# Interference stage of a quantum-style recommendation tower: real parts summed on VectorE, inverse magnitudes by a Newton step

## The diff under test

The product of the common term with the identity is kept for the imaginary sum alone; the real part is summed on VectorE from PSUM and `kept` straight into `z_t`. ScalarE evacuates and squares only the imaginary half from PSUM, and squares the real half from `z_t`. In place of root and reciprocal, ScalarE takes y = exp(-0.5 ln m - ln 4) and 32 y², and VectorE makes one Newton step, (m·32y² - 6)·y, in two fused instructions; the sign that comes out is common to all phasors and drops out of their products. All four phasors are made on VectorE, which leaves GpSimd the plane sums. The squares for the norm write to PSUM banks 6 and 7 in place of `sqr`.

```diff
@@ ScalarE
-                act.activation(z_t[par][:, n, :, :], ps[:, bank:bank + 2, :], ACT.Identity).then_inc(z_evac, 1)
+                act.activation(z_t[par][:, n, 1, :], ps[:, bank + 1, :], ACT.Identity).then_inc(z_evac, 1)
                 if not (now and t == 0 and n < 2):
-                    act.wait_ge(m_step, t * N + n - 1)
-                if n == 1 and not (now and t < 2):
-                    act.wait_ge(nrm_sq, t - 1)
-                act.activation(sqr[:, n % 2, :, :], ps[:, bank:bank + 2, :], ACT.Square).then_inc(sq_done, 1)
+                    act.wait_ge(rc_done, t * N + n - 1)
+                act.activation(sqr[:, n % 2, 1, :], ps[:, bank + 1, :], ACT.Square).then_inc(sq_imag, 1)
+                act.wait_ge(z_real, t * N + n + 1)
+                act.activation(sqr[:, n % 2, 0, :], z_t[par][:, n, 0, :], ACT.Square).then_inc(sq_done, 1)

             def root(t, n, par):
                 act.wait_ge(m_step, t * N + n + 1)
+                y, twice_y2 = sqr[:, n % 2, 0, :], sqr[:, n % 2, 1, :]
+                act.activation(y, mm[:, n % 2, :], ACT.Ln).then_inc(log_done, 1)
                 act.activation(zr[:, par, n, :], mm[:, n % 2, :], ACT.Sign, bias=tiny[:, :], scale=-1.0).then_inc(zr_sign, 1)
+                act.wait_ge(log_done, t * N + n + 1)
+                act.activation(y, y, ACT.Exp, bias=quarter[:, :], scale=-0.5).then_inc(inv_made, 1)
                 act.wait_ge(zr_sign, t * N + n + 1)
                 act.activation(zr[:, par, n, :], zr[:, par, n, :], ACT.Identity, bias=one[:, :]).then_inc(zr_done, 1)
-                act.activation(mm[:, n % 2, :], mm[:, n % 2, :], ACT.Sqrt).then_inc(rt_done, 1)
+                act.wait_ge(inv_made, t * N + n + 1)
+                act.activation(twice_y2, y, ACT.Square, scale=math.sqrt(32.0)).then_inc(rt_done, 1)
...
-                act.activation(sqr[:, 1, :, :], sup_t[par][:, :, :], ACT.Square, accum_out=norm[:, 0, par:par + 1]).then_inc(nrm_sq, 1)
+                    act.wait_ge(st_evac, t * 2)
+                act.activation(ps[:, 6:8, :], sup_t[par][:, :, :], ACT.Square, accum_out=norm[:, 0, par:par + 1]).then_inc(nrm_sq, 1)
@@ GpSimd
-            def phasors(t, par, n):
...
-            sup_tile(0, 0)
-            sup_tile(1, 1)
-            with pool.Fori(1, T // 2) as i:
-                sup_tile(2 * i, 0)
-                plane_sum(2 * i - 2, 0)
-                sup_tile(2 * i + 1, 1)
-                plane_sum(2 * i - 1, 1)
+            with pool.Fori(0, T // 2 - 1) as i:
+                plane_sum(2 * i, 0)
+                plane_sum(2 * i + 1, 1)
@@ VectorE
+            def real_part(t, par, n):
+                dve.wait_ge(z_part, (t * N + n) * 2 + 1)
+                dve.wait_ge(z_kept, t * N + n + 1)
+                dve.tensor_tensor(z_t[par][:, n, 0, :], ps[:, n % 2 * 2, :], kept[n % 2][:, :], ALU.add).then_inc(z_real, 1)
+
...
-            def reciprocals(t, n):
-                dve.wait_ge(rt_done, t * 4 + n + 1)
-                dve.reciprocal(mm[:, n % 2, :], mm[:, n % 2, :]).then_inc(rc_done, 1)
...
+            def inverse(t, n):
+                m = mm[:, n % 2, :]
+                dve.wait_ge(rt_done, t * N + n + 1)
+                dve.scalar_tensor_tensor(out=m, in0=m, scalar=HUGE, in1=sqr[:, n % 2, 1, :], op0=ALU.min, op1=ALU.mult).then_inc(twice, 1)
+                dve.wait_ge(twice, t * N + n + 1)
+                dve.scalar_tensor_tensor(out=m, in0=m, scalar=-6.0, in1=sqr[:, n % 2, 0, :], op0=ALU.add, op1=ALU.mult).then_inc(rc_done, 1)
+
+            def phasors(t, par, n):
+                dve.wait_ge(rc_done, t * N + n + 1)
+                dve.tensor_tensor(ph[par][:, n, :, :], z_t[par][:, n, :, :], mm[:, n % 2, :].unsqueeze(1).to_broadcast((P, 2, D)),
+                                  ALU.mult).then_inc(u_done, 1)
@@ VectorE, sup_tile
                     magnitudes(t, par, n)
                     if not (now and t == 0):
                         superpose(t - 1, 1 - par, n)
-                    reciprocals(t, n)
+                    if n < 3:
+                        real_part(t, par, n + 1)
+                    elif not (now and t == T - 1):
+                        real_part(t + 1, 1 - par, 0)
+                    inverse(t, n)
                     if past and n == 0:
                         norm_eps(t - 2, par)
                     if past and n == 1:
                         norm_rows(t - 2, par)
-                last_phasors(t, par)
+                    phasors(t, par, n)
@@ TensorE
                 if g >= 2:
+                    pe.wait_ge(z_real, g - 1)
                     pe.wait_ge(sq_done, g - 1)
                 for e in range(2):
                     w = weights(1 + e)
                     for k in range(KD):
-                        last = pe.matmul(ps[:, b + e, :], a[:, 1 - e, k, :], w[:, k, :], start=(k == 0), stop=False)
+                        last = pe.matmul(ps[:, b + e, :], a[:, 1 - e, k, :], w[:, k, :], start=(k == 0), stop=(e == 0 and k == KD - 1))
                     last.then_inc(z_part, 1)

                 pe.wait_ge(z_kept, g + 1)
-                for e in range(2):
-                    pe.matmul(ps[:, b + e, :], ident[:, :], kept[n % 2][:, :], start=False, stop=True).then_inc(z_mm, 1)
+                pe.matmul(ps[:, b + 1, :], ident[:, :], kept[n % 2][:, :], start=False, stop=True).then_inc(z_mm, 1)
```

More of the change, by code:

```diff
@@ L11 @@
+import math
 import concourse.bass as bass
@@ L41 @@
 TINY = 2.0 ** -126
+HUGE = 2.0 ** 127
 TERMS = 2 * N
@@ L103, in build @@
         tiny = sb("tiny", [P, 1], F32)
+        quarter = sb("quarter", [P, 1], F32)
         strm = ctx.enter_context(ExitStack())
@@ L265, in build @@
         z_evac = sem("z_evac")
+        z_real = sem("z_real")
+        sq_imag = sem("sq_imag")
         cur = sem("cur")
@@ L268, in build @@
         m_step = sem("m_step")
+        log_done = sem("log_done")
+        inv_made = sem("inv_made")
         rt_done = sem("rt_done")
+        twice = sem("twice")
         rc_done = sem("rc_done")
         u_done = sem("u_done")
-        u_last = sem("u_last")
         sup_step = sem("sup_step")
@@ L812, in keep_z @@
                 if not (isinstance(t, int) and t == 0 and n < 2):
-                    act.wait_ge(z_mm, t * 8 + 2 * n - 2)
+                    act.wait_ge(z_mm, t * N + n - 1)
+                    act.wait_ge(z_real, t * N + n - 1)
                 act.activation(kept[n % 2][:, :], ps[:, 4 + n % 2, :], ACT.Identity).then_inc(z_kept, 1)
@@ L819, in evac_z @@
                 now = isinstance(t, int)
-                act.wait_ge(z_mm, t * 8 + 2 * n + 2)
+                act.wait_ge(z_mm, t * N + n + 1)
                 if n == 0 and not (now and t < 2):
                     act.wait_ge(sup_step, t * TILE_STEPS - TILE_STEPS - 2)
-                act.activation(z_t[par][:, n, :, :], ps[:, bank:bank + 2, :], ACT.Identity).then_inc(z_evac, 1)
+                act.activation(z_t[par][:, n, 1, :], ps[:, bank + 1, :], ACT.Identity).then_inc(z_evac, 1)
                 if not (now and t == 0 and n < 2):
-                    act.wait_ge(m_step, t * N + n - 1)
@@ L836, in root @@
                 act.wait_ge(zr_sign, t * N + n + 1)
                 act.activation(zr[:, par, n, :], zr[:, par, n, :], ACT.Identity, bias=one[:, :]).then_inc(zr_done, 1)
-                act.activation(mm[:, n % 2, :], mm[:, n % 2, :], ACT.Sqrt).then_inc(rt_done, 1)
+                act.wait_ge(inv_made, t * N + n + 1)
+                act.activation(twice_y2, y, ACT.Square, scale=math.sqrt(32.0)).then_inc(rt_done, 1)
             def norm_squares(t, par):
                 act.wait_ge(sup_step, t * TILE_STEPS + TILE_STEPS)
-                if not (isinstance(t, int) and t == 0):
+                if isinstance(t, int) and t == 0:
+                    act.wait_ge(o_low, 16 * T)
+                else:
@@ L908, in sup_tile @@
                 root(t, 3, par)
-            act.wait_ge(one_set, 2)
+            act.wait_ge(one_set, 3)
             keep_z(0, 0)
@@ L1169, in _ @@
             dve.memset(tiny[:, :], TINY).then_inc(one_set, 1)
+            dve.memset(quarter[:, :], -math.log(4.0)).then_inc(one_set, 1)
             dve.sem_inc(h_evac, CREDIT_H)
@@ L1375, in magnitudes @@
                 dve.wait_ge(sq_done, t * 4 + n + 1)
[L1376 to L1380, removed]
+                if not (first and n < 2):
+                    dve.wait_ge(u_done, t * N + n - 1)
                 dve.scalar_tensor_tensor(out=mm[:, n % 2, :], in0=sqr[:, n % 2, 0, :], scalar=TINY, in1=sqr[:, n % 2, 1, :],
                                          op0=ALU.max, op1=ALU.add).then_inc(m_step, 1)
-            def reciprocals(t, n):
-                dve.wait_ge(rt_done, t * 4 + n + 1)
-                dve.reciprocal(mm[:, n % 2, :], mm[:, n % 2, :]).then_inc(rc_done, 1)
[L1388 to L1391, removed]
+            def inverse(t, n):
[8 more added lines that the diff above has]
+                                  ALU.mult).then_inc(u_done, 1)
             def strengths(t, par):
```

(6 more changed lines are left out.)

## The program it belongs to

```python
R = einsum('bnd,ned->bne', attn_r, int_Wr) - einsum('bnd,ned->bne', attn_i, int_Wi)
I = einsum('bnd,ned->bne', attn_r, int_Wi) + einsum('bnd,ned->bne', attn_i, int_Wr)
phase = arctan2(Ii * Rj - Ri * Ij, Ri * Rj + Ii * Ij)      # all pairs i, j of the 4 components
f = cos(phase) * strength[..., None]
sup_r = einsum('bijd,bjd->bd', f, R)
sup_i = einsum('bijd,bjd->bd', f, I)
norm = sqrt(sum(sup_r ** 2 + sup_i ** 2, axis=-1, keepdims=True) + 1e-08)
```

## Baseline

| what | value |
|---|---|
| median of three runs | 2974.29 us (2974.07 to 2975.44) |
| the profiled execution: time, span | 2976.1 us, 2974.3 us |
| granted TensorE clock, mean of the profiled execution | 0.998 |
| busy over the span: PE, DVE, ACT, POOL | 2938.4, 1264.0, 1148.4, 1048.0 us |
| chain that ended last, by engine | PE 94%, DVE 4%, issue 1%, ACT 1% |
| interference stage: first product, last identity product | start 2408.8 us, start 2797.4 us |
| measurement and tower after it | to 2974.3 us |

### One profiled run, no edit

How to read it: one execution, slowest core, us unless ns; L and a number is a source line. 1 busy time by engine, 2 the same in 40 slices (tenths; PEclk the granted TensorE clock), 3 DMA queues, 4 the chain that set the end, 5 groups by cost and what they waited for, 6 DMA issues and landing times.

```text
span 2974.3 us, 34834 instructions
## 1 busy us (share of the span) xinstructions
PE 2938.4 (99%) x12926; PEld 2252.3 (76%) x12926; DVE 1264.0 (42%) x1627; ACT 1148.4 (39%) x1495; POOL 1048.0 (35%) x526
## 2 busy tenths in 40 slices
PE   9999999999999999999999999999999999999998
PEld 7887888878888788887888888878888864444453
DVE  3131000320012300114027888885444428999972
ACT  2132111232112311123238878764333334555532
POOL 4444444455444344444632112133433341111110
PEclk9999999999999999999999999999999999999999
DMA  5323333344333333323531001023645386868620
GB/s 179 102 96 124 120 111 102 99 152 146 113 99 103 117 117 117 106 95 125 169 103 57 29 28 56 28 72 106 214 168 180 102 310 244 287 249 300 238 78 0
DMA packets 179218, 389.81 MB, mean 131 GB/s; under 512 B 12721, under 2 KB 105649, under 8 KB 168498
## 3 DMA queue, kind: packets, MB, share of 16 engines
q1 hardware_dynamic: 138978, 362.08, 36.3%
q10 hardware_dynamic: 39120, 26.38, 2.8%
q0 software_dynamic: 1024, 0.07, 0.1%
HBM read 327.13 MB, written 61.35 MB: 131 GB/s over the span
## 4 chain that ended last, share of the span: by engine, by line
PE 94%; DVE 4%; issue 1%; ACT 1%; POOL 0%; POOLq 0%; DVEq 0%; ACTq 0%
PE ps L336 25%; PE ps L337 25%; PE ps L338 25%; PE ps L1865 7%; PE ps L1857 4%; PE ps L1793 2%; PE ps L1870 2%; PE ps L1985 1%; DVE hT_hi L1163 1%; PE ps L1958 1%; DVE hT_lo L1165 1%; PE ps L1997 0%; PE ps L1945 0%; PE ps L1928 0%; PE ps L1899 0%
## 5 line engine op out<-in xcount | busy, mean ns | idle before, releaser
L1030 POOL TENSOR_TENSOR w_lo<-raw,w_hi 128x1024 fp32r<-128x1024 f32 x272 | 654.9, 2408 | 834.7 <-ACT w_hi L597 721.9
L597 ACT ACTIVATE w_hi<-raw 128x1024 fp32r<-128x1024 f32 x224 | 237.5, 1060 | 928.8 <-PE ps L338 924.2
L336 PE MATMUL ps<-hT_hi,w_lo 128*128 128x512 f32 x1024 | 404.3, 395 | 9.1 <-DVE hT_lo L1165 5.1
L336 PE MATMUL ps<-w_hi,x_lo 128*128 128x512 f32 x1024 | 399.0, 390 | 2.9 <-POOL w_lo L1030 2.9
L337 PE MATMUL ps<-w_lo,x_hi 128*128 128x512 f32 x1024 | 399.0, 390 | 0.0
L338 PE MATMUL ps<-w_hi,x_hi 128*128 128x512 f32 x1024 | 399.0, 390 | 0.0
L338 PE MATMUL ps<-hT_hi,w_hi 128*128 128x512 f32 x1024 | 398.7, 389 | 0.0
L337 PE MATMUL ps<-hT_lo,w_hi 128*128 128x512 f32 x1024 | 398.7, 389 | 0.0
L1222 DVE TENSOR_SCALAR stage<-ps,colt 128x512 f32<-128x512 f32 x64 | 48.1, 751 | 607.3 <-PE ps L338 597.1
L1189 DVE TENSOR_TENSOR h<-ps,b1row 128x512 f32<-128x512 f32 x64 | 39.8, 684 | 618.3 <-PE ps L338 618.3
L336 PEld LDWEIGHTS ps<-hT_hi,w_lo 128*128 128x128 f32 x1024 | 192.3, 188 | 54.4 <-DVE hT_lo L1165 12.5
(11 more groups left out here) (198 smaller groups left out, 5248.5 us busy)
## 6 DMA issues: line engine op xcount, KB each, us to landing
raw<-in_w_units SPq DMA_DIRECT2D x272, 512.0 KB, 3.5
int_b<-int_c SPq DMA_DIRECT2D x38, 1024.0 KB, 4.9
raw<-s_T SPq DMA_DIRECT2D x64, 512.0 KB, 4.5
at_t<-at_T SPq DMA_DIRECT2D x32, 768.0 KB, 6.3
int_b<-in_int_w SPq DMA_DIRECT2D x19, 1024.0 KB, 5.2
s_T<-stage ACTq DMA_DIRECT2D x64, 256.0 KB, 2.3
at_T<-out_st SPq DMA_DIRECT2D x64, 256.0 KB, 4.1
int_a<-int_c SPq DMA_DIRECT2D x14, 1024.0 KB, 5.2
```

Of the source, the lines that this page charges most:

```text
L336: pe.matmul(out, ll, rh, start=start, stop=False)
L597: act.activation(w_hi[u_slot(u, static)][:, :], raw[static % RAW][:, :], ACT.Identity).then_inc(hi_done, 1)
L1030: pool.tensor_tensor(lo, raw[slot][:, :].rearrange("p (k b) -> p k b", k=2) if len(lo.shape) == 3 else raw[slot][:, :], hi.bitcast(F32), A ...
```

## Expected

TensorE bound the interference stage at 48.7 us a tile; after the change VectorE was to bind. Eight tiles at 46.5 us, 2.2 saved each, gave 18 us in all and 2956 us, range 2946 to 2968.

## Measured

The kernel needs nearly the same time, 0.48% less.

The changed kernel takes 2961.51 us (median of five runs, 2959.81 to 2962.39) against 2975.44 us for the kernel before (2974.07 to 2976.55). The ratio is 0.9952, 95% interval 0.9942 to 0.9963: about 14 us faster, roughly half of the 27 us of TensorE work that the change takes out.

The account below looks back on a forecast made before the run.

Parts of the forecast that it names:

- TensorE bound the stage: Interference stage: TensorE has no gap, 100 of 100 us busy, with VectorE at 95.91 beside it.
- 27 us was the most to be had: Whole kernel: four products fewer a tile cut TensorE's need by 3.4 to 45.3 us, at most 27 us.
- VectorE would bind next: Interference stage after the change: VectorE binds, its busy time falling 1.0 us a tile, from about 46.8 to 45.8.
- The three more phasor products on VectorE: VectorE, each tile: three more phasors of 1440 ns add 4.3 us.
- VectorE's wait for the weight terms: Interference stage: this wait for ScalarE, 5.8 us in 200 or 1.4 a tile, should shrink.
- the one on ScalarE: ScalarE, each tile: two table loads of 1283 ns; the inverse may come half a microsecond late in the norm's-root step.
- The sentence on the tail: After the interference stage: the end follows, GpSimd makes no phasors any more, TensorE's tail work stays as it was.
- The strongest way to a slower kernel: ScalarE's four roots lengthen 2.6 us each, two without slack; tile 52 us, kernel about 3000 us; slower had 0.07.
- 18 us forecast: Whole kernel: a tile of 46.5 us saves 2.2 us, 18 us in all; faster had 0.86.

## Review

### Why the prediction was right, and where its size was off

The main cause of the outcome: before the change TensorE (100 of 100 us) and VectorE (96 of 100) were both all but full in the interference stage, so the kernel gets faster only where both are relieved. The change relieves TensorE by 0.86 us a step, 27.5 us in all, and makes room on VectorE with the Newton step; VectorE's chain, at 47.6 us for a tile of four steps, sets the pace once it has caught up with TensorE, and 13.9 us of the 27.5 arrive. With the Newton step and the phasors alone the kernel took 2975.4 us, with the real sums alone 2975.5: no gain from either.

- The forecast said that TensorE bound the stage, and that 27 us was the most to be had. That was right. With 14 products a step the tile stayed at 48.94 us however short VectorE's work was. With the table loads and most of the plane sums cut out, the kernel got to 2950.2 us.
- It said that VectorE would bind next, with 1.0 us less busy time a tile. That was right in the sum: 46.9 us busy of a 48.95 us tile before, about 46.0 of 47.6 after. Two of its terms were off and nearly cancelled. The three more phasor products on VectorE were put at 1440 ns each, the mean of such products before, and cost 1225: that mean had been raised by GpSimd's plane sum (real plus imaginary plane of an earlier tile), which ran on into that operation (1.50 us where it did, 1.22 where it did not). And VectorE's wide product, the one of four components with their weights, got 0.95 us longer in a tile, because the plane sum, which had lain mostly under a reciprocal, now begins just ahead of that product.
- It said that VectorE's wait for the weight terms that ScalarE makes, 1.4 us a tile, would shrink. That was right: 5.8 us in 200 became 0.4.
- The step that failed is the one on ScalarE, that there would be two table loads a tile and half a microsecond of delay. There are nine loads, the logarithm and the exponential each bring their own, and the inverse of the second component comes 0.94 us late. With copies in place of logarithm and exponential the tile took 46.56 us and the kernel 2955.1 us: 6.4 us less, the largest single piece of what was missing.
- The sentence on the tail, that TensorE's work there stays as it was, missed 5.2 us: VectorE and ScalarE end the stage later behind TensorE than before, TensorE waits 3.59 us for the measurement's first copy, behind two table loads, and its next eight products take 5.40 us for 3.60. The loads are not the whole of it: with copies in place of logarithm and exponential TensorE waited for VectorE there, 2.31 and 1.16 us, and the stretch from the measurement's first product to the tower's still took 105.3 us, against 106.8 in the changed kernel and 101.6 before.
- The strongest way to a slower kernel, a table load for every logarithm and exponential, came true in its condition, and its price was wrong: 52 us a tile were forecast, with two roots that have no slack, and 47.6 measured. All four roots have some 8 us of VectorE's work to run under. Two of them are tight indeed: the second component's, behind the norm's root and its load, comes 0.94 us late, not by the 2.6 us of two loads, and the fourth's is in time by 0.4 us, but only while the plane sum holds up the wide product. With most plane sums cut out it came 0.49 us late, and a tile got 0.38 us shorter, not 0.95.

That the size came as near as it did, 18 us forecast and 13.9 measured, is in part luck. The forecast multiplied the saving of one tile by eight, 2.2 us each; with the tile as measured, 47.6 us and not 46.5, that way gives 10.8. The stage saved 20.6, because TensorE ran its first 18 steps of 32 at its own pace, before VectorE or ScalarE had held it up at all; and the 5.2 us of the tail, which the forecast put at nothing, took part of that back.

The Trainium skill, page "ScalarE: Activation LUTs", section "Table sets: the hidden batching unit", says that a logarithm followed by an exponential takes one load, as one set has both. This trace disagrees: 17 loads ahead of the logarithm and 17 ahead of the exponential in 200 us, for 17 pairs. (The program has a sign function between the two; what it would load without that was not tried.) The measurement decides: count the loads in a trace, not in a list of sets.

The Trainium skill, page "SBUF — State Buffer", section "Who interferes with whom", says that a VectorE instruction with two inputs from SBUF contends with a GpSimd instruction that reads SBUF, and that the order of issue decides who is blocked. The trace agrees: the wide product took 3.24 us for 2.29 where the plane sum began 0.33 us earlier. With the Newton step alone the plane sum began 0.14 us after the wide product; then the plane sum took 3.28 us, the wide product its 2.29, and the VectorE operation after that 2.17 for 1.22.

### What to carry to other kernels

Where two engines are both above 95% in a stage, moving work from one to the other can gain nothing by itself, as here: first make room on the receiver, and price each half of the change as if it stood alone. A slow instruction can be a hiding place: when a 3.3 us reciprocal goes, look at what used to run under it on another engine, and what that will meet now. Table loads are paid only where the result is awaited: find the steps in the loop whose root has no slack, rather than multiplying the loads by their length. A cost can hide another: cutting the plane sum alone gave 0.38 us a tile, and 0.95 where the loads were cut too, so look at the tile's length and not only at the operation that got shorter.

### What was not expected of the hardware

After the 3.59 us wait in the measurement, the windows view gives TensorE a granted clock of 0.72 from 2795 to 2801 us (the wait ends at 2795.39), a mix of its two levels, 1.2 and 2.4 GHz:

```profile
2795.00:2801.00 6.00, 5.61 (x9) 2.39 (x10) 5.93 (x11) 3.20 (x6) 0.00 (x0) 0.72 0.76 270
```

Eight products took 5.40 us there for 3.60. With most of the plane sums cut out the same wait, 3.59 us, was followed by a clock of 1.00 and products of 3.70 us, so a wait of this length need not bring the drop. With the real sums alone it came after a shorter wait, 2.83 us: 0.74. What tells these cases apart was not tried.

A table load costs 1.28 us and next to nothing around it: in the timeline above the load of line 845 starts 0.02 us after the norm's root ends.
